# Layer-0 input turned by VectorE blocks instead of TensorE, with new instruction orders, in a two-layer graph-attention kernel

### What is the reference?

```
# layer 0 (weights used as x @ W.T)
q, k, v = x @ Wq.T, x @ Wk.T, x @ Wv.T + bv          # split into 12 heads of 32
scores  = einsum(q, k) * 384**-0.5 + (adj + adj)
p       = softmax(where(any(scores != 0, row), scores, -inf)); p = nan_to_num(p)
x       = layernorm(x + einsum(p, v) @ Wo.T + bo)
# layer 1
q, k, v = x @ Wq + bq, x @ Wk + bk, x @ Wv + bv
scores  = einsum(q, k) / sqrt(32) + beta * adj
p       = softmax(where(adj > 0, scores, -9e15))
out     = layernorm(x + einsum(p, v))
```

### What does the change do?

x is read twice. A first copy is read in blocks of 32 nodes by 96 features (`load_q`, four DMAs a pair) so that VectorE's 32x32 block flip (`flip_x`) yields the turned x in SBUF, with features dealt to partitions in another order; the layer-0 weights' rows are read in the same order (`load_rows`). `transpose_x` and its two bank names go. ScalarE takes the high part from SBUF, and GpSimd instead of VectorE subtracts the low part. The second copy lands in `x_bo`, where the bias is added in place. The tiles of the layer norms (`y`, statistics) get one buffer per graph, the ring has 26 names, the weights are staged in other places, the pipeline starts one iteration earlier, and all engines have new orders of calls.

```diff
-FIRST, LAST = -1, PAIRS + 3
-LOOP_FROM = 7
-LOOP_N = PAIRS - 1 - LOOP_FROM
+FIRST, LAST = -2, PAIRS + 3
+LOOP_FROM = 8
+LOOP_N = PAIRS - 2 - LOOP_FROM
...
-RING_USERS = ["pv0_0", "ot_0", "g1_0", "v0_1", "g1_1", "v1_0", "g1_2", "pv1_1",
-              "xt0", "wo_0", "v1_1", "xt1", "ot_1", "pv0_1", "g1_3", "g0_0",
-              "g1_4", "g0_1", "g0_2", "wo_1", "g0_3", "g0_4", "g1_5", "g0_5",
-              "pv1_0", "x1t0", "x1t1", "v0_0"]
+RING_USERS = ["pv1_1", "wo_0", "g1_2", "g1_3", "g1_4", "g0_0", "ot_1", "pv0_1",
+              "g0_1", "v1_1", "g0_2", "wo_1", "g0_3", "g1_5", "g0_4", "pv1_0",
+              "x1t0", "g0_5", "v0_0", "x1t1", "ot_0", "v0_1", "pv0_0", "v1_0",
+              "g1_0", "g1_1"]
 RING = 4
-assert len(RING_USERS) % RING == 0
...
-        x_in = [sb(f"x_in{b}", [P, 2, D]) for b in range(2)]
+        x_q = sb("x_q", [P, 2 * NB, QD])
...
+        xT = sb("xT", [P, C, G2])
...
-        y = [sb(f"y{l}", [P, D]) for l in range(2)]
+        y = [[sb(f"y{l}_{g}", [P, D]) for g in range(2)] for l in range(2)]
+        norm = [[sb(f"norm{l}_{g}", [P, 11]) for g in range(2)] for l in range(2)]
...
+            def load_q(q):
+                if q.valid():
+                    sp.wait_ge(xflip_done, q.count(1, 0, 0))
+                    for i in range(NB):
+                        sp.dma_start(x_q[HD * i:HD * (i + 1), :, :],
+                                     x[bass.ds(2 * q.index(), 2)].rearrange("g (j a) d -> a (g j) d", j=NB)[:, :, QD * i:QD * (i + 1)]
+                                     ).then_inc(xq_loaded, 16)
+
             def load_x(q):
                 if q.valid():
-                    b = q.parity
-
-                    sp.wait_ge(xt_done, q.plus(-2).count(1, 1, 1))
-                    sp.wait_ge(x_bo_done, q.plus(-2).count(1, 1, 1))
+                    sp.wait_ge(y0_done, q.plus(-2).count(1, 1, 1))
                     for g in range(2):
-                        sp.dma_start(x_in[b][:, g, :], x[bass.ds(2 * q.index() + g, 1)].rearrange("g (j a) d -> a j (g d)", j=NB)
-                                     ).then_inc(x_loaded[b], 16)
+                        sp.dma_start(x_bo[q.parity][:, g, :], x[bass.ds(2 * q.index() + g, 1)].rearrange("g (j a) d -> a j (g d)", j=NB)
+                                     ).then_inc(x_loaded[q.parity], 16)
...
+            def load_rows(i):
+                for k in range(NB):
+                    sp.dma_start(w_stage[i][HD * k:HD * (k + 1), :, :],
+                                 wts[i][QD * k:QD * (k + 1), :].rearrange("(c b) o -> b c o", c=C)).then_inc(w_loaded[i], 16)
+
+
+            load_q(Pair(0, 0))
+            load_rows(WV0)
...
+                m4, m3, m2, m1, p1, p2 = (n.plus(-4), n.plus(-3), n.plus(-2), n.plus(-1), n.plus(1), n.plus(2))
+
+                load_adj1(m2)
                 if not is_peeled(r, off, -1):
                     load_adj0(p1)
+                if not is_peeled(r, off, -2):
+                    load_q(p2)
+                spread_probs(0, m1, 1)
                 spread_probs(1, m3, 0)
+                load_x(n)
                 spread_probs(0, n, 0)
-                load_adj1(m1)
+                store(m4, 0)
+                spread_probs(1, m3, 1)
+                keep_x1(m2)
                 store(m4, 1)
-                spread_probs(1, m3, 1)
 
...
-            def transpose_x(q, g, r):
-                if q.valid():
-                    pe.wait_ge(*last_read(read, BANK[f"xt{g}"], r))
-                    read[BANK[f"xt{g}"]] = (xt_lo_done, q.off, 1, g, 1)
-                    pe.wait_ge(x_loaded[q.parity], q.loads(2))
-                    for c in range(C):
-                        mm = pe.transpose(ring(f"xt{g}")[:, c * P:(c + 1) * P],
-                                          x_in[q.parity][:, g, c * P:(c + 1) * P], ident[:])
-                    mm.then_inc(xt_done, 1)
...
+                    pe.wait_ge(lo_done[layer], q.count(1, g, 1))
...
                 scores(0, n, 0, r)
-                attend(0, m1, 0, r)
-                transpose_out1(m4, 0, r)
+                project_v(1, m2, 0, r)
                 project_qk(1, m2, 0, r)
-                project_v(0, n, 1, r)
                 project_qk(1, m2, 1, r)
-                project_v(1, m2, 0, r)
+                attend(1, m4, 1, r)
+                project_out0(m1, 0, r)
+                scores(1, m3, 1, r)
                 project_qk(1, m2, 2, r)
-                attend(1, m4, 1, r)
-                scores(1, m3, 1, r)
-                transpose_x(p1, 0, r)
-                project_out0(m1, 0, r)
-                project_v(1, m2, 1, r)
-                transpose_x(p1, 1, r)
-                scores(0, n, 1, r)
+                project_qk(1, m2, 3, r)
+                project_qk(1, m2, 4, r)
+                project_qk(0, p1, 0, r)
                 transpose_out1(m4, 1, r)
                 attend(0, m1, 1, r)
-                project_qk(1, m2, 3, r)
-                project_qk(0, p1, 0, r)
-                project_qk(1, m2, 4, r)
+                scores(0, n, 1, r)
                 project_qk(0, p1, 1, r)
+                project_v(1, m2, 1, r)
                 project_qk(0, p1, 2, r)
                 project_out0(m1, 1, r)
                 project_qk(0, p1, 3, r)
+                project_qk(1, m2, 5, r)
                 project_qk(0, p1, 4, r)
-                project_qk(1, m2, 5, r)
+                attend(1, m3, 0, r)
+                transpose_x1(m1, 0, r)
                 project_qk(0, p1, 5, r)
                 scores(1, m2, 0, r)
-                attend(1, m3, 0, r)
-                transpose_x1(m1, 0, r)
+                project_v(0, p1, 0, r)
                 transpose_x1(m1, 1, r)
-                project_v(0, p1, 0, r)
+                transpose_out1(m3, 0, r)
+                project_v(0, p1, 1, r)
+                attend(0, n, 0, r)
...
+            load_rows(WQ0)
+            load_rows(WK0)
...
+            def rows_xT(g):
+                return xT[:, :, g * N:(g + 1) * N].rearrange("p c (j a) -> p c a j", j=NB)
 
             def high_xT(q, g):
                 if q.valid():
-                    act.wait_ge(xt_done, q.count(1, g, 1))
+                    act.wait_ge(xflip_done, q.count(1, g, 1))
                     if g == 0:
                         act.wait_ge(v_done[0], q.count(1, 0, 0))
                         act.wait_ge(g_done[0], q.count(3, 0, 0))
-                    act.activation(xT_hi[:, :, g * N:(g + 1) * N],
-                                   ring(f"xt{g}")[:, 0:D].rearrange("p (c n) -> p c n", c=C), ACT.Copy
-                                   ).then_inc(xt_hi_done, 1)
+                    act.activation(xT_hi[:, :, g * N:(g + 1) * N].rearrange("p c (a j) -> p c a j", j=NB), rows_xT(g), ACT.Copy).then_inc(xt_hi_done, 1)
...
-                exps(0, m1, 1, 10, 12)
-                exps(1, m3, 0, 0, 2)
+                exps(1, m3, 0, 2, 4)
                 high_o0T(m1, 0)
-                exps(1, m3, 0, 2, 6)
+                exps(1, m3, 0, 4, 12)
                 qk_out(1, m2, 0, r)
-                exps(1, m3, 0, 6, 12)
                 qk_out(1, m2, 1, r)
-                exps(0, n, 0, 0, 4)
+                high_xT(p1, 0)
+                high_xT(p1, 1)
+                if is_peeled(r, off, -1):
+                    high_weights(WO0)
+                exps(0, n, 0, 0, 2)
+                out1T_out(m4, 1)
+                exps(0, n, 0, 2, 6)
                 qk_out(1, m2, 2, r)
+                exps(0, n, 0, 6, 8)
+                exps(1, m3, 1, 0, 2)
+                qk_out(1, m2, 3, r)
+                qk_out(1, m2, 4, r)
+                exps(0, n, 0, 8, 12)
+                high_o0T(m1, 1)
+                qk_out(0, p1, 0, r)
+                exps(1, m3, 1, 2, 6)
+                qk_out(0, p1, 1, r)
+                exps(1, m3, 1, 6, 12)
+                qk_out(0, p1, 2, r)
                 norm_apply1(m4, 0)
-                exps(0, n, 0, 4, 8)
-                high_xT(p1, 0)
-                out1T_out(m4, 1)
-                exps(0, n, 0, 8, 10)
-                high_xT(p1, 1)
-                exps(1, m3, 1, 0, 2)
-                exps(0, n, 0, 10, 12)
-                exps(1, m3, 1, 2, 6)
-                high_o0T(m1, 1)
-                exps(1, m3, 1, 6, 8)
-                qk_out(1, m2, 3, r)
-                exps(1, m3, 1, 8, 10)
-                qk_out(0, p1, 0, r)
-                qk_out(0, p1, 1, r)
-                qk_out(0, p1, 2, r)
-                qk_out(1, m2, 4, r)
+                qk_out(0, p1, 3, r)
                 norm_apply0(m1, 0)
-                exps(1, m3, 1, 10, 12)
-                exps(0, n, 1, 0, 4)
-                qk_out(0, p1, 3, r)
+                qk_out(1, m2, 5, r)
+                exps(0, n, 1, 0, 6)
+                high_x1T(m1, 0)
                 qk_out(0, p1, 4, r)
-                qk_out(1, m2, 5, r)
-                exps(0, n, 1, 4, 6)
+                exps(0, n, 1, 6, 8)
+                out1T_out(m3, 0)
                 norm_apply0(m1, 1)
-                exps(0, n, 1, 6, 8)
```

(202 more changed lines are left out.)

7 lines of the change are left out of this document (1 added, 6 removed).

### Where does the old version spend its time?

One profiled execution on the slowest core, in us unless ns is written; L12 is line 12 of the kernel. 1 busy time (PEld: TensorE's weight loads), 2 busy tenths in 40 slices (PEclk: granted clock), 3 DMA queues, 4 the chain that ended last, 5 costly groups with the idle time before them and its releaser, 6 DMA issues.

```text
span 2167.2 us, 86729 instructions
## 1 busy us (share of the span) xinstructions
PE 2072.6 (96%) x23808; PEld 1911.8 (88%) x23808; DVE 1858.4 (86%) x8451; ACT 1835.6 (85%) x7688; POOL 1517.4 (70%) x2060
## 2 busy tenths in 40 slices
PE   5899999999999999999999999999999999999974
PEld 4799999999999999999999999999999999999963
DVE  2588898998898898898898898899899899889874
ACT  4489889888888888888988888988888988888874
POOL 3567777777777777777777777777777777777752
PEclk8899999999999999999999999999999999999986
DMA  4255565555565555565555556556556556555544
GB/s 127 62 132 143 136 155 145 135 152 138 137 153 137 137 153 139 134 153 141 139 146 149 132 145 151 136 140 154 135 139 152 144 136 152 139 137 151 132 120 107
DMA packets 234778, 300.33 MB, mean 139 GB/s; under 512 B 26704, under 2 KB 226384, under 8 KB 234576
## 3 DMA queue, kind: packets, MB, share of 16 engines
q1 hardware_dynamic: 234576, 298.43, 55.0%
HBM read 46.67 MB, written 25.17 MB: 33 GB/s over the span
## 4 chain that ended last, share of the span: by engine, by line
PE 73%; DVE 11%; issue 9%; POOL 3%; DMA 1%; DVEq 1%; SPq 1%; ACT 1%; POOLq 0%; ACTq 0%
PE r_bank L371 18%; PE r_bank L373 17%; PE r_bank L372 17%; PE s_bank L421 9%; PE r_bank L437 7%; DVE neg_s L699 5%; PE r_bank L354 2%; PE r_bank L449 2%; DVE x1T_lo L721 1%; DMA prob0T<-flip 1%; DVE neg_max L699 1%; DVE flip L715 1%; PE r_bank L364 1%; DVE v L776 1%; DVE sum_neg L748 1%
## 5 line engine op out<-in xcount | busy, mean ns | idle before, releaser
L594 ACT ACTIVATE prob<-neg_s,neg_max 128x128 f32<-128x128 f32 x3072 | 1190.4, 394 | 97.8 <-DVE flip L715 81.2
L594 ACT ACTIVATION_READ_ACCUMULATOR prob<-neg_s,neg_max 128x1 f32 x3072 | 593.1, 193 | 0.0
L919 POOL TENSOR_TENSOR prob<-prob,inv_sum 128x512 f32<-128x512 f32 x384 | 388.9, 1041 | 257.3 <-DVE inv_sum L787 257.3
L699 DVE CUSTOM_DVE_ANT_0 neg_s<-s_bank,bias 128x128 f32<-128x128 f32 x1536 | 334.7, 285 | 67.3 <-PE s_bank L421 63.7
L371 PE MATMUL r_bank<-xT_hi,w_hi 128*128 128x256 f32 x1152 | 329.2, 286 | 20.8 <-DVE xT_lo L721 19.3
L371 PE MATMUL r_bank<-x1T_hi,w_hi 128*128 128x256 f32 x1152 | 338.2, 294 | 6.7 <-DVE x1T_lo L721 3.3
L699 DVE CUSTOM_DVE_ANT_0 neg_s<-s_bank,adj 128x128 f32<-128x128 f32 x1536 | 333.4, 285 | 3.4 <-issue 2.8
L373 PE MATMUL r_bank<-xT_hi,w_lo 128*128 128x256 f32 x1152 | 328.0, 285 | 0.0
L372 PE MATMUL r_bank<-xT_lo,w_hi 128*128 128x256 f32 x1152 | 327.9, 285 | 0.0
L373 PE MATMUL r_bank<-x1T_hi,w_lo 128*128 128x256 f32 x1152 | 326.3, 283 | 0.0
L372 PE MATMUL r_bank<-x1T_lo,w_hi 128*128 128x256 f32 x1152 | 325.6, 283 | 0.0
(11 more groups left out here) (82 smaller groups left out, 5332.0 us busy)
## 6 DMA issues: line engine op xcount, KB each, us to landing
prob0T<-flip SPq DMA_DIRECT2D x512, 192.0 KB, 3.5
prob1T<-stage SPq DMA_DIRECT2D x512, 192.0 KB, 3.6
x_in<-in_x_dram SPq DMA_DIRECT2D x128, 192.0 KB, 3.6
x_late<-x SPq DMA_DIRECT2D x64, 384.0 KB, 4.2
out_dram<-y SPq DMA_DIRECT2D x128, 192.0 KB, 2.4
adj<-in_adj_dram SPq DMA_DIRECT2D x256, 64.0 KB, 2.4
stage<-in_L_gnn_Wv_dram SPq DMA_DIRECT2D x1, 576.0 KB, 5.8
stage<-in_L_gnn_Wq_dram SPq DMA_DIRECT2D x1, 576.0 KB, 6.7
```

Of the source, the lines that this page charges most:

```text
L594: act.activation(prob[layer][:, h, :], neg_s[layer][:, h, :], ACT.Exp, bias=neg_max[layer][:, h:h + 1], scale=-1.0, accum_out=row_sum[laye ...
L699: dve.tensor_tensor_reduce(neg_s[layer][:, h, :], s_bank[b][:, (h // HC) * N:(h // HC + 1) * N], (adj0, bias1)[layer][q.parity][:, g, :], ...
L919: pool.tensor_tensor(prob[0][:, hs, :], prob[0][:, hs, :], inv_sum0[:, hs].unsqueeze(2).to_broadcast([P, HC, N]), ALU.mult).then_inc(probn ...
```

### How fast was the old version?

| what | value |
|---|---|
| median of 3 runs | 2168.59 us (2166.12 to 2169.29) |
| profiled execution: its time / its span | 2169.0 us / 2167.2 us |
| granted TensorE clock, mean over the span | 0.981 |
| TensorE busy (matmul) | 2072.6 us, 96% |
| VectorE busy | 1858.4 us, 86% |
| ScalarE busy | 1835.6 us, 85% |
| GpSimd busy | 1517.4 us, 70% |
| DMA queue q1 | 298.43 MB, 55.0% of 16 engines' span |
| chain that ended last | PE 73%, DVE 11%, issue 9% |
| VectorE 32x32 block flip of 1536 elements per partition, mean | 1776 ns |

### What happened to the run time?

Run time went down by 1.1%.

The changed kernel takes 2145.64 us (median of 4 runs, 2143.33 to 2146.77) against 2168.77 us before: ratio 0.9893, 95% interval 0.9882 to 0.9905. That is 23 us faster where 60 were forecast, and 0.6 us outside the range on the slow side. The profiled execution took 2146.77 us with a span of 2144.8 us.

The account below looks back on a forecast made before the run. The prediction took TensorE, busy 694.5 of 700 us, as the bound: 2169 - 60 (transposes) - 5 (wait for layer 1's values) + 5 (new waits) = 2109 us, range 2082 to 2145.

Parts of the forecast that it names:

- the change came out faster, as forecast: Whole kernel: faster than before, with chance 0.85, against same 0.04 and slower 0.11.
- time taken off TensorE comes off the end, as long as the others keep up: Steady pairs: TensorE, busy 694.5 of 700 us, is the bound, so time saved there shortens the kernel if other engines follow.
- six transposes, 55 to 68 us, say 60: TensorE, each pair: dropping six transposes saves 0.86 us by slots or 1.07 us by busy time, 60 us over 64 pairs.
- the only wait, 9.2 us, I count 5: TensorE's steady stretch: its wait for layer 1's values, 9.2 us in 1700, may shrink with new orders, saving 5 us.
- The added work lay beside the path: VectorE's 444 ns flip replaces a 526 ns subtraction; GpSimd gets two 1.02 us subtractions per pair; x's second read adds 25 MB.
- The rival that was named: Where the ring wraps, TensorE waits for ScalarE's eviction; with slower DMAs, 1.3 us a pair gives 2185 us; slower 0.11.
- The start: I count nothing: Kernel start: loads on two queues but one more iteration, counted as no change in time.

### Why was the prediction wrong?

**The main cause of the 23 us was not in the prediction: VectorE's loop came to lie elsewhere in its program.** In the kernel before, every turn of the two-pair loop (the jump back to its start) moved 5 instruction packets of 8 KB, VectorE started 0.7 to 1.0 us late behind the turn, and the pair behind it took 32.65 to 32.9 us instead of 31.77. In the changed program the loop lies elsewhere, and its turns moved none between 1000 and 1960 us. Moving only VectorE's loop in the kernel before, with 48 idle semaphore increments ahead of it, took away the packets and the late starts and gave 2142.1 us, 25.5 us faster. The same kind of shift in the changed kernel, by 40 increments, brought the packets back and gave 2186.8 us. Without the packets, the old work and the new take 2142.1 and 2145.6 us, each 0.9893 of the kernel before measured beside it: on equal footing the change shows no gain. With packets in both, they take 2167.6 and 2186.8 us, and the change loses 19. So that the change came out faster, as forecast, was luck.

**The step "time taken off TensorE comes off the end, as long as the others keep up" failed.** It read the limit off busy shares (694.5 of 700 us) and left "keep up" to total load. With the transposes left out of the old loop and nothing else touched, the kernel took 2170.5 us against 2168.4 beside it: no gain, and 31.72 us for a pair that is not behind the turn, where it had been 31.77. TensorE's weight loads then waited 0.47 us at the layer-0 scores for VectorE to read the score banks. By the starts of its blocks TensorE lost 0.32 us ahead of those scores and 0.37 us inside them, as much as the transposes had taken. VectorE had 10% idle time, but none in the 16 us in which it reads those banks. It then waits itself for TensorE's next scores, so that in the old order the two engines bound the pair together at 31.7 us.

**The term "six transposes, 55 to 68 us, say 60" was mis-sized for what it returns.** By the prediction's busy times and slots they take 0.86 to 1.07 us a pair. In a pair that is not behind the turn the transposes held TensorE 0.72 us by start times. In the changed kernel that time is gone, and 0.11 us more at the other transposes. But its 18 projections of a pair hold TensorE 23.4 us instead of 22.9, since more of them stand behind small matmuls (1.16 to 1.24 us for such a one by starts, 1.07 for the same behind a projection). Another 0.24 to 0.31 us a pair is new: in one pair a wait for ScalarE (0.24), in the other 0.31 us inside the layer-0 scores behind the turn, for which no view names another engine. That leaves 31.69 against 31.77 us, 0.08 us a pair or 5 us in all. The transposes are worth more than this in the new order itself: with as many of them put back the changed kernel took 2180.0 us and still moved almost no packets. By these runs the new orders and the added work cost about 38 us against the old order's 2142.1, and leaving the transposes off returned 34. That such joints, where TensorE goes from one kind of block to another, have a fixed price is not shown: joining two blocks of small matmuls in the new order changed nothing (2145.3 us), since the joint inside the block took 0.16 us more.

**The term "the only wait, 9.2 us, I count 5" was the one that mattered.** The prediction took these 9.2 us, TensorE's wait for layer 1's values, for a small wait that new orders might shrink. They were the visible end of the turn's loss: 27 waits from 300 to 2000 us, one a turn, each for the values that VectorE had started late. The whole loss shows in the pair lengths, 31.77 and 32.65 us in turn. It came to 25.5 us when it was removed alone.

**The added work lay beside the path, as said, but its sizes were off.** VectorE's flip took 568 ns against 444 estimated. ScalarE's copy of the high part, which now reads SBUF in another order, took 925 ns against 474 before and was not counted. GpSimd's subtraction took 1222 ns against 1020. With transposes of the same number put back on TensorE the changed kernel rose 34 us while TensorE waited for no other engine, so TensorE and not one of these sets its pair.

**The rival that was named exists and is small.** It was a wait for ScalarE's eviction of a bank where the ring of names wraps, at 1.3 us a pair. There the attend behind two layer-1 projections does wait for ScalarE: 0.17 us on average in every second pair (4.5 us in 26), which moves it 0.24 us. The price of this rival was also summed wrongly: 1.3 us in each of 64 pairs on top of 2109 us is 2192, not 2185.

**"The start: I count nothing" missed a cost of 8 us.** The first product starts at 20.9 us instead of 16.0, because the flip stands behind three weight subtractions on VectorE, and ScalarE's copies and GpSimd's two subtractions follow. Pair 8 begins 8.1 us later; where the other 3 us arise was not traced. Against the kernel before with its loop moved, pair 8 begins 7.6 us later, which is more than the steady pairs give back (31.77 to 31.70 us, 3 us over 48 pairs).

### What carries over to other kernels?

Before crediting a change inside a loop, measure the length of each iteration from one recurring instruction: an alternation with the loop's unrolling and an instruction queue at work in the DMA view point to program code being fetched again at each turn, and some idle instructions ahead of the loop (40 and 48 here) test it in one run. Compare two versions only when neither loop moves instruction packets, or an accident of program length is taken for the merit of the change. And a busy share near 100% does not say that work taken from that engine shortens the period; leave the work out in the old order, and see whether a wait takes its slot.

### What did the runs show of the hardware that was not expected?

- The place of the loop in VectorE's program alone moved the same work by 25.5 us of 2168 (5 instruction packets of 8 KB a turn or none), and in another order by 41 us of 2146.
- The late start behind a turn is not one size: 0.84 us on average in one kernel and 2.4 us, up to 3.5, in the other, with the same 5 packets. Why is not settled.
- Straight code showed little of the loss: with 28 pairs written out, 69 and 66 instruction packets on two queues in 700 us went with pairs of 31.75 to 32.44 us, 31.88 on average, against 31.77 and 32.65 in turn.
- Three 128x128 transposes hold TensorE 0.31 us ahead of a projection, 0.47 us ahead of scores, by the starts of the blocks.
